# A state-space layer and a mixture of experts in one kernel: weights loaded two blocks ahead, mixed blocks in 64-column products, and a reordered drain

**Profiler page.** One profiled execution on the slowest core, in us unless ns is written; L12 is line 12 of the kernel. 1 busy time (PEld: TensorE's weight loads), 2 busy tenths in 40 slices (PEclk: granted clock), 3 DMA queues, 4 the chain that ended last, 5 costly groups with the idle time before them and its releaser, 6 DMA issues.

```text
span 308.3 us, 10553 instructions
## 1 busy us (share of the span) xinstructions
PE 280.0 (91%) x2948; PEld 250.3 (81%) x2949; DVE 191.4 (62%) x886; ACT 208.4 (68%) x725; POOL 146.1 (47%) x149
## 2 busy tenths in 40 slices
PE   2999999999999995599979999999999999996791
PEld 2987678778778674599979999999999999994580
DVE  2237769899899896544775356555555566651262
ACT  1475566575675552568867888888888888895074
POOL 1200000757657557676577776555555564435010
PEclk9989999999999999589999999999999999999897
DMA  6999930111112112676676632222222222100894
GB/s 217 304 322 359 418 148 2 49 40 58 51 41 61 44 51 79 225 266 220 208 251 227 220 101 72 67 72 65 69 71 69 71 65 64 44 13 6 291 298 93
DMA packets 28859, 41.53 MB, mean 135 GB/s; under 512 B 4699, under 2 KB 18420, under 8 KB 28432
## 3 DMA queue, kind: packets, MB, share of 16 engines
q1 hardware_dynamic: 24032, 31.54, 32.3%
q0 software_dynamic: 4352, 8.79, 8.2%
q10 hardware_dynamic: 432, 0.67, 0.7%
HBM read 21.76 MB, written 11.50 MB: 108 GB/s over the span
## 4 chain that ended last, share of the span: by engine, by line
PE 75%; DMA 8%; DVE 6%; issue 4%; SPq 2%; ACT 1%; POOL 0%; ACTq 0%; DVEq 0%; POOLq 0%
PE bank L806 17%; PE bank L828 16%; PE bank L606 5%; PE bank L801 5%; PE bank L592 4%; DMA shared<-w1s 4%; PE bank L583 4%; PE bank L789 3%; PE bank L906 3%; PE bank L818 3%; PE bank L644 2%; PE bank L567 2%; PE bank L631 2%; DMA small<-in_small 2%; PE bank L683 2%
## 5 line engine op out<-in xcount | busy, mean ns | idle before, releaser
L1957 POOL DMA_INDIRECT yrows<-shared,idi x72 | 76.5, 1063 | 56.2 <-ACT shared L1863 25.3
L1936 POOL DMA_INDIRECT xrows<-rows_all,sli x64 | 62.4, 975 | 75.6 <-DVE sli L1176 57.0
L1840 ACT ACTIVATE shared<-bank,shared 128x128 f32<-128x128 f32 x256 | 73.0, 368 | 20.4 <-PE bank L806 20.4
L806 PE MATMUL bank<-shared 128*128 128x128 f32 x512 | 69.4, 280 | 0.0
L828 PE MATMUL bank<-w2s,shared 128*128 x512 | 68.6, 278 | 0.0
L806 PEld LDWEIGHTS bank<-shared 128*128 128x128 f32 x512 | 64.0, 197 | 0.1
L828 PEld LDWEIGHTS bank<-w2s,shared 128*128 128x128 f32 x512 | 63.1, 194 | 0.0
L1517 DVE COPY shared<-w1s 128x644 f32 x39 | 19.6, 502 | 19.5 <-issue 19.5
L1863 ACT ACTIVATE shared<-shared,idg 128x128 f32<-128x128 f32 x72 | 30.0, 419 | 1.7 <-DVE shared L1528 1.7
L1531 DVE TENSOR_TENSOR shared<-bank,shared 128x128 f32<-128x128 f32 x64 | 18.4, 288 | 16.4 <-PE bank L828 14.8
L789 PE MATMUL bank<-cst,shared 128*128 128x128 f32 x72 | 20.6, 286 | 6.2 <-DMA shared<-w1s 6.1
(11 more groups left out here) (222 smaller groups left out, 475.1 us busy)
## 6 DMA issues: line engine op xcount, KB each, us to landing
shared<-w1s SPq DMA_DIRECT2D x25, 322.0 KB
shared<-xrows SPq DMA_DIRECT2D x64, 70.0 KB
w1s<-in_w1T SPq DMA_DIRECT2D x1, 4128.0 KB, 24.8
w2s<-in_w2T SPq DMA_DIRECT2D x1, 4096.0 KB, 22.9
w1s<-yrows SPq DMA_DIRECT2D x8, 512.0 KB, 7.5
yrows<-shared,idi POOLq DMA_INDIRECT x72
xrows<-zrow SPq DMA_DIRECT2D x1, 1120.0 KB, 13.7
xp_all<-in_xp SPq DMA_DIRECT2D x1, 1024.0 KB, 7.7
```

The lines of the kernel that those rows point to most:

```text
L806: m = mm(hidden_bank(u)[:, f * P:(f + 1) * P], w[:, f * P:(f + 1) * P], xbT[u][:, :], start=True, stop=True)
L1840: m = act(hT[u][:, f * P:(f + 1) * P], hidden_bank(u)[:, f * P:(f + 1) * P], ACT.Gelu, bias=w[:, F + f:F + f + 1])
L1936: po.indirect_dma_start(out=xrows, out_offset=bass.IndirectOffsetOnAxis(ap=sli[:, g, k:k + 1], axis=0), in_=rows_all[:, g, :], in_offset=N ...
L1957: po.indirect_dma_start(out=yrows, out_offset=bass.IndirectOffsetOnAxis(ap=idi[r][:, 0:1], axis=0), in_=yw[r][:, :], in_offset=None, bound ...
```

**Starting point.**

| | before |
|---|---|
| time, median of 3 runs (lowest to highest) | 310.11 us (309.13 to 310.41) |
| profiled execution: its time, its span | 310.55 us, 308.3 us |
| PE, ACT, DVE, POOL busy share of the span | 91%, 68%, 62%, 47% |
| granted PE clock, 124 to 132 us; 136 to 150 us | 0.50; 1.00 |
| chain that ended last: PE, DMA, DVE | 75%, 8%, 6% |

**Reference program.**

```python
logits = -dist2 + jnp.einsum('bld,ed->ble', x, rw) + rb
topv, topi = jax.lax.top_k(logits, TOP_K)
w = jax.nn.softmax(topv, axis=-1)
hidden = jax.nn.gelu(jnp.einsum('bld,efd->blef', x, w1) + b1, approximate=False)
exp_out = jnp.einsum('blef,edf->bled', hidden, w2) + b2
sel = jnp.take_along_axis(exp_out, topi[..., None], axis=2)
fused = jnp.sum(w[..., None] * sel, axis=2)
```

**Change tried.** The weights of the early blocks get semaphores of their own (`w_got`) and, from the fourth block on, are sent for together with the rows of the block two before; `rows_transpose` waits for the rows alone and `hidden` for the weights. In a mixed block each 128-column product of `hidden` becomes two of 64 columns, the turning of the rows becomes two products with the identity, and the copy of the second expert's second weights moves from ScalarE to GpSimd, three blocks ahead. In the drain the product for the early table and its copy, the first block's turn and `hidden` stand further forward, and the copy of the second block's turned rows further back. The four `sent` semaphores become one.

```diff
# SyncE
+            def weights_from(b, ex):
+                if b >= RB:
+                    sp.wait_ge(w_got[b % RB], 16 * (b // RB))
+                if b >= 2 * RB:
+                    sp.wait_ge(s3["ht_act"], b - 2 * RB + 1)
+                    sp.wait_ge(s3["yb_dve"], b - 2 * RB + 1)
+                sp.dma_start(early_weights(b)[:], w1s[:, bass.ds(ex, 1), :].rearrange("p o f -> p (o f)")
+                             ).then_inc(w_got[b % RB], 16)
...
-                if b.peeled and 2 <= b.off < NE:
+                if b.peeled and b.off < NE - 2:
...
+                    ahead = max(0, min(2, b.off - 2))
...
                     sp.dma_start(xb[b.slot(RB)][:], xrows[bass.ds(r, P), :]).then_inc(got[b.slot(RB)], 16)
-                    sp.dma_start(early_weights(b.off)[:], w1s[:, bass.ds(ex, 1), :].rearrange("p o f -> p (o f)")
-                                 ).then_inc(got[b.slot(RB)], 16)
+                    weights_from(b.off + ahead, ex)
+                    if b.off in (2, 3):
+                        weights_in(b.off + ahead + 1)
# TensorE, rows_transpose
+                if b.mixed():
+                    for h in range(2):
+                        m = mm(turned_rows()[h * HB:(h + 1) * HB, :], xb[b.slot(RB)][:, h * HB:(h + 1) * HB], ident,
+                               start=True, stop=True, skip_group_check=True)
+                    m.then_inc(s3["bt_mm"], 1)
+                    return
# TensorE, hidden
+                if b.peeled and b.off < NE:
+                    pe.wait_ge(w_got[b.off % RB], b.dma(RB))
...
                         for h, wh in enumerate((w, w1d[b.slot(RB)])):
-                            m = mm(hidden_bank(u)[:, f * P + h * HB:f * P + (h + 1) * HB], wh[:, f * P:(f + 1) * P],
-                                   xbT[u][:, h * HB:(h + 1) * HB], start=True, stop=True, skip_group_check=True)
+                            for k in range(2):
+                                m = mm(hidden_bank(u)[k * HB:(k + 1) * HB, f * P + h * HB:f * P + (h + 1) * HB],
+                                       wh[:, f * P + k * HB:f * P + (k + 1) * HB], xbT[u][:, h * HB:(h + 1) * HB],
+                                       start=True, stop=True, skip_group_check=True)
# TensorE, the drain
+            early_blocks()
             y_transpose(6)
-            early_blocks()
...
             rows_transpose(Step(0, 4, 0, True))
-            positions(6)
+            skip_products(7)
...
-            moe(0)
+            hidden(Step(0, 4, 0, True))
+            positions(6)
+            rows_transpose(Step(0, 4, 1, True))
# VectorE, the drain
+            early_table()
             causal0(15)
...
             res_moments(6)
-            early_table()
# ScalarE: take_w2 goes out of step3; the drain
+            bt_copy(Step(0, 4, 0, True))
             gate_exp(6)
-            bt_copy(Step(0, 4, 0, True))
             square(7)
-            bt_copy(Step(0, 4, 1, True))
             log_ms(7)
             inv_rms(7)
             act(warm[:], ones[:, 0:1], ACT.Gelu)
+            bt_copy(Step(0, 4, 1, True))
             gelu(Step(0, 4, 0, True))
# GpSimd
+                po.tensor_copy(w2d[b.slot(2)][:].rearrange("p f d -> p (f d)"),
+                               w2s[:, bass.ds(ex, 1), :, :].rearrange("p o f d -> p (o f d)")).then_inc(s3["w2_pool"], 1)
+
+            def returned(b):
+
+                if b.peeled and b.off + 3 < NBLK and b.back(-3).mixed():
+                    take_w2(b.back(-3))
+                give(b)
```

More of the change, by code:

```diff
@@ L91, in rows_got @@
     def rows_got(self, ring):
-        early = 16 * ((NE - 1 - self.off % ring) // ring + 1)
-        if self.peeled and self.off < NE:
-            return 2 * self.dma(ring)
         if not self.mixed():
-            return self.dma(ring) + early
-        return 16 * (NF // ring) + early + 32 * ((self.off - NF) // ring + 1)
+            return self.dma(ring)
+        return 16 * (NF // ring) + 32 * ((self.off - NF) // ring + 1)
     def outs(self):
@@ L388, in block_and_moe @@
         s1 = {n: sem(n) for n in names.split()}
-        sent, sent2 = sems("sent", TOPK), sems("sent_late", TOPK)
+        sent, sent2 = sem("sent"), sem("sent_late")
         cnt_mm, c2, tb_mm, tab_done = (sem(n) for n in "cnt_mm c2 tb_mm tab_done".split())
         cnt0_mm, c1, tb0_mm, var_dve, pow_pool = (sem(n) for n in "cnt0_mm c1 tb0_mm var_dve pow_pool".split())
-        names3 = "bt_mm h_mm yb_mm bt_act w1_dve w2_act ht_act yb_dve yw_act c_id id_dve gt_dve"
+        names3 = "bt_mm h_mm yb_mm bt_act w1_dve w2_pool ht_act yb_dve yw_act c_id id_dve gt_dve"
         s3 = {n: sem(n) for n in names3.split()}
         got = sems("got", RB)
+        w_got = sems("w_got", RB)
         put = sems("put", YB)
@@ L451, in _, with two_entries @@
             sp.wait_ge(ld["experts"], 16 * 3)
+            def weights_from(b, ex):
[6 more added lines that the diff above has]
+                             ).then_inc(w_got[b % RB], 16)
             def weights_in(b):
                 ex = sp.value_load(tbi[0:1, 0, b:b + 1], min_val=0, max_val=E - 1)
-                sp.dma_start(early_weights(b)[:], w1s[:, bass.ds(ex, 1), :].rearrange("p o f -> p (o f)")).then_inc(got[b % RB], 16)
-            for k in range(TOPK):
-                sp.wait_ge(sent[k], 16 * 2 * EARLY)
+                weights_from(b, ex)
+            sp.wait_ge(sent, 16 * TOPK * 2 * EARLY)
+            def two_entries(b, ahead):
+                flat, width = tbi[0:1, :, :].rearrange("p k b -> p (k b)"), tbi.shape[2]
+                return flat[:, b + ahead:b + width + 1:width - ahead]
             def rows_in(s):
@@ L466, in rows_in @@
                     sp.wait_ge(tab_done, 2)
-                    for k in range(TOPK):
-                        sp.wait_ge(sent2[k], 16 * (NT - 2 * EARLY))
+                    sp.wait_ge(sent2, 16 * TOPK * (NT - 2 * EARLY))
                 if b.had(RB):
@@ L483, in rows_in @@
                         sp.wait_ge(s1["yi_mm"], NT)
-                    if b.had(2 * RB):
-                        sp.wait_ge(s3["ht_act"], b.back(2 * RB).count())
-                        sp.wait_ge(s3["yb_dve"], b.back(2 * RB).count())
+                    ahead = max(0, min(2, b.off - 2))
                     _, (ex, r) = nc.values_load_multi_w_load_instructions(
-                        tbi[0:1, 0:2, b.off:b.off + 1].rearrange("p k b -> p (k b)"), engines=[mybir.EngineType.SP], min_val=0,
+                        two_entries(b.off, ahead), engines=[mybir.EngineType.SP], min_val=0,
                         max_val=E * S - P, skip_runtime_bounds_check_because="the table holds counts and starts of rows that are cut")
@@ L496, in rows_in @@
                 sp.dma_start(xb[b.slot(RB)][:], xrows[bass.ds(r, P), :]).then_inc(got[b.slot(RB)], 16)
-                if b.peeled and b.off < 2:
-                    weights_in(b.off)
             run_steps(sp, rows_in, NF, 4, LO3, NBLK)
@@ L793, in hidden @@
                 pe.wait_ge(s3["bt_act"], b.count())
-                if not (b.peeled and b.off < NE):
+                if b.peeled and b.off < NE:
+                    pe.wait_ge(w_got[b.off % RB], b.dma(RB))
+                else:
                     pe.wait_ge(s3["w1_dve"], b.val(1, 1 - NE))
@@ L812, in expert_out @@
                     ex = expert_at(mybir.EngineType.PE, b.entry(0))
-                    pe.wait_ge(s3["w2_act"], b.off - NF + 1)
+                    pe.wait_ge(s3["w2_pool"], b.off - NF + 1)
                     pe.wait_ge(s3["ht_act"], b.count())
@@ L852, in _ @@
             pe.wait_ge(tab_done, 1)
-            skip_products(7)
             pe.wait_ge(ld["experts"], 16 * 3)
@@ L1842, in gelu @@
                 m.then_inc(s3["ht_act"], 1)
[L1844 to L1855, removed]
             def weigh(b):
@@ L1865, in step3 @@
             def step3(s):
-                steps = ((bt_copy, -1), (take_w2, 0), (gelu, 0), (weigh, 2))
+                steps = ((bt_copy, -1), (gelu, 0), (weigh, 2))
                 if s.peeled and s.off == NBLK - 1:
-                    steps = ((weigh, 2), (take_w2, 0), (gelu, 0))
+                    steps = ((weigh, 2), (gelu, 0))
                 for fn, lag in steps:
@@ L1936, in send_one @@
                 po.indirect_dma_start(out=xrows, out_offset=bass.IndirectOffsetOnAxis(ap=sli[:, g, k:k + 1], axis=0),
-                                      in_=rows_all[:, g, :], in_offset=None).then_inc((sent if m_ < EARLY else sent2)[k], 16)
+                                      in_=rows_all[:, g, :], in_offset=None).then_inc(sent if m_ < EARLY else sent2, 16)
             def send(m_):
@@ L1959, in give, with take_w2 @@
                                       oob_is_err=False).then_inc(put[r], 16)
+            def take_w2(b):
+                if b.off >= NF + 2:
+                    po.wait_ge(s3["yb_mm"], b.back(2).count())
+                else:
+                    po.wait_ge(ld["experts"], 16 * 3)
+                    for j in range(RB, YB):
```

(6 more changed lines are left out.)

**Predicted.** TensorE was taken as full in the mixed blocks, with ScalarE setting the pace after the change; the drain and block 16 waited for weights. Terms 4.6 + 2.2 + 1.6 = 8.4 us gave 301.7 us, range 298.5 to 305.8.

**Outcome.** Change in run time: -1.6%.

The changed kernel took 305.04 us (median of 4 runs, 303.96 to 305.90) against 309.62 us for the kernel before beside it (308.44 to 310.41): a ratio of 0.9838, 95% interval 0.9800 to 0.9876. Over all its runs of this study the kernel before lay between 308.32 and 311.52 us. The profiled execution of the changed kernel took 304.69 us with a span of 302.6 us, 5.7 us shorter than the span before.

What follows compares the result with a forecast made beforehand.

Steps and rivals of the forecast that it cites:

- 4.6 us for the mixed blocks: Eight mixed blocks: each falls from about 3.0 to 2.4 us through faster `hidden` products and less ScalarE work, 4.6 us.
- 2.2 for the drain: Drain: table some 2.9 us earlier, first `hidden` near 123 instead of 127.7 us; 2.2 us of the 4.7 counted.
- 1.6 for the wait at block 16: Block 16: weights sent for two blocks sooner remove most of TensorE's 2.04 us wait, 1.6 us.
- the new products would run as `expert_out`'s halves do: Mixed blocks: `hidden` falls from 15.3 to about 8 us, some 0.9 us less per block.
- ScalarE would then set the pace: Mixed blocks: ScalarE sets the pace with 1.75 us of gelu and an estimated 0.6 us of copies per block.
- its weight copy had to leave: Mixed blocks: ScalarE's weight copy, 0.67 us per block, leaves for GpSimd; the block goes to 2.4 us.
- The early table: Drain: the table, standing at 119.3 us before, comes some 2.9 us earlier.
- TensorE then stood idle until 128.0: Drain: second block's copy stands behind square roots and table load on ScalarE, so TensorE idles until about 128 us.
- The rival forecast, 313 us: Early blocks: SyncE held back 0.5 us for each of some 22, nothing won in mixed blocks; 313 us; slower 0.04.

**Why the prediction was right, and where its terms were wrong.**

The forecast was faster, 301.7 us with a range of 298.5 to 305.8; measured were 305.04, inside the range at its slow end. Of the 8.4 us forecast, 4.6 came. The three terms were 4.6 us for the mixed blocks, 2.2 for the drain and 1.6 for the wait at block 16. By the two traces they came to 3.6 less a loss of 0.7 that was not in the sum, to 0.6, and to 1.3; the last of these came near its forecast for a reason that the forecast did not have.

**The main cause of the measured gain is the products of 64 columns in the mixed blocks.** The eight `hidden` took 15.3 us as products of 128 columns and 8.9 us as twice as many of 64, two of which run side by side in the two halves of the array. The step from one mixed block to the next fell from 2.96 to 2.45 us, 3.6 us over seven steps. The eighth block gave nothing: TensorE then waited 2.1 us for the last gelu. With the old products and the old single turn of the rows put back the kernel took 307.43 us, 2.4 of the 4.6 us won, and the step was 2.96 us again. The Trainium skill, TensorEngine Tiling (Array Packing), Key Properties, says that different tiles of the array can load weights and multiply in parallel; the trace agrees: a block's 32 products of 64 columns took 0.93 us, its 16 of 128 columns 1.73.

**The forecast for the mixed blocks (3.0 to 2.4 us a block) was nearly right, the reason only in part.** That the new products would run as `expert_out`'s halves do was right. That ScalarE would then set the pace was right too, for three steps of 2.1 us each. But the step by which its weight copy had to leave for the block to fall from 3.0 to 2.4 us was wrong. With that copy put back on ScalarE the mean step was 2.49 us and the time 305.09, no different. ScalarE's load with the copy had been summed from the durations of single operations (3.0 us), while in a full queue they start 2.55 us apart a step. And moving the copy had been taken as free: what it won on ScalarE it cost on GpSimd, where VectorE's copies and two-input operations became longer beside it (224 to 347 ns, 496 to 579 ns in the mean) and the last three steps took 2.74 to 2.93 us. With the copy cut to one column the mean step fell to 2.24 us and the time to 302.66. The Trainium skill, SBUF — State Buffer, Who interferes with whom, says that GpSimd shares a pair of ports with VectorE under an exclusive lock, and that a VectorE copy in its two-port mode, or a VectorE operation with two inputs in SBUF beside a GpSimd instruction that reads SBUF, contends for it; the trace agrees: the reduction, with one input, stayed at 161 ns.

A further 0.7 us was lost where full and mixed blocks meet and was not in the sum: the turn of the rows as two products takes 0.27 to 0.37 us from its start to the next product's, in place of 0.11. With the single transpose back, the two steps there took 1.9 us each instead of 2.25.

**The drain gave 0.6 us, not 2.2.** The early table came 2.8 us sooner (119.2 to 116.4 us) and the first `hidden` at 122.9 us, as forecast, and TensorE then stood idle until 128.0, as forecast. The term was mis-sized behind that point: 4.9 us of work at half clock was left before block 2 could start, so it started at 133.16 us instead of 133.74. The idle time was the order on ScalarE: the copy of the second block's turned rows stood behind two short steps for the last pair and a table load of 1.28 us. With that one copy put ahead of them, TensorE's idle time there fell from 2.65 to 0.55 us, block 2 started 2.4 us sooner, the granted clock from 128 to 133 us was 0.92 instead of 0.50, and the kernel took 302.45 us. So the change left about as much in the drain as was forecast to be won there.

**The wait at block 16 went, but not by the lead.** The forecast took sending the weights two blocks sooner as the cause. Without any lead the kernel took 304.66 us, with no wait for weights. What seems to matter is that `hidden` waits for the weights itself, a block's work behind the turn of the rows: with the turn waiting for them too and no lead, blocks 2 to 24 took 46.2 us, in five traces with the separate wait and the same drain 43.9 to 45.2, before the change 45.8. That is not shown beyond doubt. The joint wait has one trace, of its slowest run; its times, 304.01 to 307.16 us, take in the 304.28 to 305.10 of the separate wait without lead; and whether the lead would do with a joint wait was not tried. Of the 2.3 us won at block 16, 1.0 was lost again by block 24. The traces put that to GpSimd: its scatters of finished blocks stand behind those of the last pair's rows, VectorE waits 5.3 us for them, and rows are then sent for late. This was read from the traces and not tested.

The last 0.9 us of the gain in span lie behind the start of the last block's `hidden`, in the final sums, which the change does not touch: from the first of the eight groups of sums to the end of the span it was 19.0 us in the profile before and 17.8 in the one after; 0.3 us had been lost on the way there. The second group took 1.92 us and 1.12, each with four products of the same shape, at a granted clock of 0.58 (291 to 294 us) and 1.00 (286 to 288 us). What set the clock there is open; the medians, 4.6 us apart, show less of it than the spans.

**The rival forecast, 313 us**, had SyncE held back by the early loads and no gain from the halves. Neither showed. Its price was also added up wrongly: 0.5 us for each of 22 blocks is 11 us, which on 310.11 gives 321, or 317 if the other two terms still came, not 313.

**What to carry to other kernels.**

A load should be waited for by the operation that reads it, not by an earlier one that happens to share a semaphore: here one block of slack with no lead took 304.66 us, two blocks of lead 305.04. Before an operation is moved off an engine, take that engine's load from start to start in a full stretch, not from the sum of durations, and look at whom the new engine shares a port with. When a stretch is pulled forward, ask which small operation on another engine the next step needs: one copy behind a table load took 2.4 us here.

**What the runs showed of the hardware that was not expected.**

- With weights of 128 columns a product cost the same whether 128 or 64 columns moved: 0.89 us for 8 products and 1.73 us for 16, 0.11 us each. With weights of 64 columns, in two halves side by side, a pair cost 1.02/8 = 0.13 us with 128 moving columns and 0.93/16 = 0.06 us with 64. So in the old `hidden` the moving columns did not set the price; that the loading of the weights did is an inference.
- Beside a GpSimd copy of 0.62 us a VectorE operation that takes 0.22 us alone took 0.79 us, and one of 0.15 us took 0.59 us.
